# Swin layer norms: POOL's power -1/2 moved from 128x8 statistics to 128x512 spread variances

**Profile.** One profiled execution on the slowest core, in us unless ns is written; L12 is line 12 of the kernel. 1 busy time (PEld: TensorE's weight loads), 2 busy tenths in 40 slices (PEclk: granted clock), 3 DMA queues, 4 the chain that ended last, 5 costly groups with the idle time before them and its releaser, 6 DMA issues. The chain is left out here.

```text
span 6076.8 us, 106230 instructions
## 1 busy us (share of the span) xinstructions
PE 5592.6 (92%) x42656; PEld 2451.0 (40%) x42656; DVE 4286.6 (71%) x6781; ACT 3924.1 (65%) x4349; POOL 2596.5 (43%) x2260
## 2 busy tenths in 40 slices
PE   6999999999999978999999997999998799999566
PEld 2222222222222222222222223666665566666355
DVE  6666666666666638999999995766665566666477
ACT  4777777777777755777776773555554455555465
POOL 2565665666566641222112213555554455555000
PEclk9999999999999988999999997999998899999688
DMA  1110101011010012111111100000000111111243
GB/s 32 25 25 17 27 15 32 9 34 25 15 27 9 15 27 47 39 39 28 25 25 39 32 15 22 19 21 21 19 19 19 24 21 19 23 19 17 74 128 91
DMA packets 214412, 179.02 MB, mean 29 GB/s; under 512 B 175713, under 2 KB 178529, under 8 KB 204705
## 3 DMA queue, kind: packets, MB, share of 16 engines
q1 hardware_dynamic: 213920, 172.23, 12.8%
HBM read 112.78 MB, written 47.71 MB: 26 GB/s over the span
## 5 line engine op out<-in xcount | busy, mean ns | idle before, releaser
L214 POOL TENSOR_TENSOR a_sum_p<-a_sum_p,a_p 128x512 f32<-128x512 f32 x960 | 1231.4, 1283 | 733.1 <-ACT a_p L265 731.0
L265 ACT ACTIVATE a_p<-a_s_ps 128x1024 f32<-128x1024 f32 x1024 | 1042.2, 1018 | 435.1 <-PE a_s_ps L460 429.3
L714 DVE TENSOR_SCALAR_CACHE_REDUCE a_p<-a_s_ps 128x1024 f32<-128x1024 f32 x1024 | 1212.8, 1222 | 69.8 <-PE a_s_ps L778 39.8
L680 ACT ACTIVATE a_p<-a_p,a_nrow 128x4096 f32<-128x4096 f32 x256 | 949.8, 3711 | 412.9 <-DVE a_nrow L717 412.9
L473 PE MATMUL a_acc<-a_p,a_vt 128*64 128x512 f32 x4096 | 1104.2, 617 | 0.6 <-ACT a_accs L251 0.6
L790 PE MATMUL a_acc<-a_p,a_vs 128*64 128x512 f32 x4096 | 1000.8, 610 | 1.0
L345 DVE TENSOR_SCALAR_CACHE_REDUCE a_srow<-a_s_ps 128x1024 f32<-128x1024 f32 x512 | 626.5, 1224 | 345.7 <-PE a_s_ps L448 345.7
L355 DVE TENSOR_REDUCE a_mparts<-a_s_ps 128x1 f32<-128x1024 f32 x512 | 626.3, 1223 | 239.0 <-PE a_s_ps L448 239.0
L987 POOL TENSOR_TENSOR w_p<-w_p,w_nmx 128x1024 f32<-128x1024 f32 x256 | 486.7, 1901 | 568.8 <-DVE w_nmx L1120 568.8
L448 PE MATMUL a_s_ps<-a_ks,a_qs 96*128 96x512 f16 x2048 | 627.2, 388 | 17.7 <-DMA a_ks<-a_hb 12.9
L460 PE MATMUL a_s_ps<-a_qs,a_ks 97*128 97x512 f16 x2048 | 620.6, 385 | 2.6 <-DMA a_qs<-a_mrow 2.1
(11 more groups left out here) (167 smaller groups left out, 7453.0 us busy)
## 6 DMA issues: line engine op xcount, KB each, us to landing
bl_s<-bl_drow SPq DMA_DIRECT2D x8, 2048.0 KB, 7.2
a_xa<-x SPq DMA_DIRECT2D x8, 1024.0 KB, 7.5
a_xr<-x SPq DMA_DIRECT2D x16, 512.0 KB, 6.8
a_rden<-a_rrow SPq DMA_DIRECT2D x64, 128.0 KB, 2.9
after_attention<-a_res SPq DMA_DIRECT2D x64, 128.0 KB, 2.4
a_xa<-after_attention SPq DMA_DIRECT2D x8, 1024.0 KB, 7.5
a_xr<-after_attention SPq DMA_DIRECT2D x16, 512.0 KB, 8.5
a_qs<-a_packed SPq DMA_DIRECT2D x32, 256.0 KB, 4.7
```

What stands on the lines that cost most here:

```text
L214: e.tensor_tensor(sum_p[:, y], sum_p[:, y], p[:, kt % NP, CH:UQ], ALU.add).then_inc(addp_done, 1)
L265: e.activation(p[:, kt % NP], s_ps[:, slot_b(kt)].rearrange("p a n -> p (a n)"), ACT.Exp).then_inc(exp_done, 1)
L680: e.activation(p[:, s], p[:, s], ACT.Exp, bias=nrow[:, s:s + 1], accum_out=z[:, s:s + 1]).then_inc(exp_done, 1)
L714: e.tensor_scalar(p[:, s, c * PW:c * PW + PW], s_ps[:, c % 2].rearrange("p a n -> p (a n)"), 1.0, None, ALU.mult, ALU.max, accum_out=nm[:, ...
```

**Old kernel.**

| | before |
|---|---|
| median time | 6076.59 us |
| the profiled execution's own time | 6078.6 us |
| its span in the profile | 6076.8 us |
| TensorE matmul (PE) busy | 5592.6 us (92%) |
| TensorE weight load (PEld) busy | 2451.0 us (40%) |
| VectorE (DVE) busy | 4286.6 us (71%) |
| ScalarE (ACT) busy | 3924.1 us (65%) |
| GpSimd (POOL) busy | 2596.5 us (43%) |

**Reference program.**

```python
def layernorm(x, g, b, eps=1e-05):
    mu = x.mean(-1, keepdims=True)
    var = ((x - mu) ** 2).mean(-1, keepdims=True)
    return (x - mu) * jax.lax.rsqrt(var + eps) * g + b

t = layernorm(t, pe_g, pe_b)                  # once, ahead of the first block
for i, shift in enumerate((0, SHIFT)):        # two blocks
    # h = layernorm(x, n1g, n1b); window attention; x = shortcut + o
    # h2 = layernorm(x, n2g, n2b); x = x + gelu(h2 @ f1w + f1b) @ f2w + f2b
    ...
```

**Patch.** The sum of squares becomes one matmul with the same 128x128 matrix that takes the means, so that every channel's row holds its pixel's variance. ScalarE copies all 128x512 values with EPS added, POOL raises all of them to the power -1/2, and VectorE multiplies by that tile in SBUF. The spread by TensorE and its wait are gone; the counts of `norm_ps` go from three to two for each norm. The small second matrix `half_w` is no longer loaded.

```diff
-        half_w = sb("half_w", [128, 2])
-        minus_half = sb("minus_half", [128, 2])
+        minus_half = sb("minus_half", [128, 1])
-        var = sb("var", [128, 2, 4, 2])
-        rstd = sb("rstd", [128, 2, 4, 2])
+        var = sb("var", [128, 2, CH])
+        rstd = sb("rstd", [128, 2, CH])
...
             def power(st, n):
                 e.wait_ge(norms_done[st], n * 3 + 2)
-                e.tensor_tensor(rstd[:, st], var[:, st], minus_half[:].unsqueeze(1).broadcast_to([128, 4, 2]), ALU.pow)\
+                e.tensor_tensor(rstd[:, st], var[:, st], minus_half[:].broadcast_to([128, CH]), ALU.pow)\
                     .then_inc(rs_done[st], 1)
...
             def variance(st, n):
-                e.wait_ge(norm_ps[st], n * 3 + 2)
-                e.activation(var[:, st].rearrange("p a h -> p (a h)"), (lin_c[:] if st else lin_a[:, 0])[:, 0:8],
-                             ACT.Copy, bias=EPS).then_inc(norms_done[st], 1)
+                e.wait_ge(norm_ps[st], n * 2 + 2)
+                e.activation(var[:, st], lin_c[:] if st else lin_a[:, 0], ACT.Copy, bias=EPS).then_inc(norms_done[st], 1)
...
             def normal(st, n):
-                e.wait_ge(norm_ps[st], n * 3 + 3)
-                e.tensor_tensor(xn[:, st], xc[:, st], lin_c[:] if st else lin_a[:, 0], ALU.mult).then_inc(normv_done[st], 1)
+                e.wait_ge(rs_done[st], n + 1)
+                e.tensor_tensor(xn[:, st], xc[:, st], rstd[:, st], ALU.mult).then_inc(normv_done[st], 1)
...
-            def square_sums(st, n):
+            def square_means(st, n):
                 e.wait_ge(norms_done[st], n * 3 + 1)
-                bank = lin_c[:] if st else lin_a[:, 0]
-                for a in range(4):
-                    ins = e.matmul(bank[:, 2 * a:2 * a + 2], sq[:, st, a * 128:a * 128 + 128], half_w[:],
-                                   start=True, stop=True)
-                ins.then_inc(norm_ps[st], 1)
-
-            def spread(st, n):
-                e.wait_ge(rs_done[st], n + 1)
-                for a in range(4):
-                    for h in range(2):
-                        r = slice(64 * h, 64 * h + 64)
-                        bank = lin_c[r] if st else lin_a[r, 0]
-                        ins = e.matmul(bank[:, a * 128:a * 128 + 128], rstd[:, st, a, h:h + 1].broadcast_to([128, 64]),
-                                       ident[:], start=True, stop=True)
-                ins.then_inc(norm_ps[st], 1)
+                e.matmul(lin_c[:] if st else lin_a[:, 0], mean_w[:], sq[:, st], start=True, stop=True).then_inc(norm_ps[st], 1)
```

More of the change, by code:

```diff
@@ L910, in _swin @@
         loads = [(cols, "cols"), (wqk, "wqk2"), (wv, "wv2"), (vb, "vb2"), (wp, "wp2"), (w1, "w12"), (w2, "w22"),
-                 (mean_w, "mean_w"), (half_w, "half_w"), (ident, "ident"), (hmask, "hmask"), (rel, "rel"), (mask, "mask")]
+                 (mean_w, "mean_w"), (ident, "ident"), (hmask, "hmask"), (rel, "rel"), (mask, "mask")]
         NLOAD = 16 * len(loads)
@@ L1096, in centre @@
             def centre(st, n, src):
-                e.wait_ge(norm_ps[st], n * 3 + 1)
+                e.wait_ge(norm_ps[st], n * 2 + 1)
                 e.tensor_tensor(xc[:, st], src, lin_c[:] if st else lin_a[:, 0], ALU.subtract).then_inc(normv_done[st], 1)
             def normal(st, n):
-                e.wait_ge(norm_ps[st], n * 3 + 3)
-                e.tensor_tensor(xn[:, st], xc[:, st], lin_c[:] if st else lin_a[:, 0], ALU.mult).then_inc(normv_done[st], 1)
+                e.wait_ge(rs_done[st], n + 1)
+                e.tensor_tensor(xn[:, st], xc[:, st], rstd[:, st], ALU.mult).then_inc(normv_done[st], 1)
             def add_bias(n):
@@ L1336, in _ @@
                 if u == 0 and has_a and LA == 2:
-                    square_sums(0, a * LA)
+                    square_means(0, a * LA)
                 if u == 3 and has_a:
@@ L1350, in _ @@
                         first_mean(a)
-                if u == 2 and has_a:
-                    spread(0, a * LA + LA - 1)
                 if u == 2 and has_c:
-                    square_sums(1, c)
+                    square_means(1, c)
                 if quad(n):
@@ L1358, in _ @@
                     turn_o(c)
-                if u == 0 and has_a and LA == 2:
-                    spread(0, a * LA)
                 if u == 1 and has_c:
@@ L1363, in _ @@
                 if u == 1 and has_a:
-                    square_sums(0, a * LA + LA - 1)
+                    square_means(0, a * LA + LA - 1)
                 if u == 2 and has_a:
                     query_key(a)
-                if u == 2 and has_c:
-                    spread(1, c)
                 if u == 3 and b is not None and LA == 2:
```

**Predicted.** The prediction took POOL's in-order powers to bound the Swin stages: 160 x 79.1 = 12,660 us, less 240 us, plus some 100 us for colder matmuls, on 6,077 us: about 18,600 us, between 17,400 and 19,200.

**After the run.** The changed kernel takes 19383.64 us (median of 19382.21 and 19385.07) against 6076.59 us: 3.19 times as long, with a 95% interval of 3.178 to 3.193. That is 13,307 us more. The direction was as forecast; the time lies 784 us above the forecast 18,600 us and 184 us above the top of the range.

The account below looks back on a forecast made before the run.

Parts of the forecast that it names:

- The cost of a column: POOL's power in each norm: 157 ns per column, so 80.8 us for 512 columns, 79.1 us more than now.
- All of it reached the end: POOL works in order, so nearly all added power time reaches the end: 160 x 79.1 = 12,660 us.
- the removed matmuls: Square sums and spread on TensorE give way to one matmul: each norm's chain 1.5 us shorter, 240 us over 160.
- colder matmuls: TensorE's matmuls between the powers run colder, adding some 100 us.
- The forecast's strongest rival: POOL's 1645 ns mostly fixed, 512-column power about 2.7 us, TensorE keeps 2.7 us per norm: about 5,650 us; faster 0.04.

Follow-up runs that it names:

- longer fills: The changed kernel with 93, 96 and 93 unread constant matmuls, instead of 87, 91 and 89, keeping TensorE at work ahead of its waits for powers: 19083.99 us.

**Why the change cost 13,307 us, and why the forecast of 18,600 us was too low.**

**The main cause.** POOL's power costs time by the column, and the change gave it 512 columns instead of 8. One power went from 1.645 to 81.93 us, 160 of them by 12,845 us, of the 13,307 us that were lost. Two runs close in on it from both sides. With a multiplication in the power's place, and all else as changed, the kernel took 6038.5 us, 0.7% less than before. With the kernel before and only the power widened it took 19,177.8 us. Everything else in the change and all that follows from it makes up the other 462 us.

**The cost of a column was read rightly from two small sizes.** The forecast took 549 ns for one column and 1645 ns for eight, argued from undisturbed records that the difference is not waiting, and drew a line: 157 ns a column and 80.8 us for 512. Measured are 81.93 us, and 159.3 ns a column between 8 and 512. The extra 1.1 us is 1.4% of a power but makes 185 us over 160 of them (12,845 us against the 12,660 us of the forecast).

The Trainium skill, in "GPSIMD Engine Reference", section 3.1, puts a two-input elementwise operation at about 2.6 cycles for an element in each of its cores, at 1.2 GHz. An estimate from that page is 512 x 2.6 / 1.2 = 1.1 us for this tile. The trace agrees for plain arithmetic: 1.04 us for the multiplication and 1.28 us for additions of this size. The power is far outside it: 79 times the multiplication.

**All of it reached the end, as forecast.** POOL takes its list in order, and behind each power stand the masked keys (1.04 us each) and the subtraction of the maxima (1.90 us each), which the next quads need. VectorE waited 12,718 us for the powers, out of the 13,108 us that they lasted.

**The step that failed: that the removed matmuls would make each norm's chain 1.5 us shorter, 240 us in all.** The forecast took square sums of 1.0 us and a spread of 2.3 us away and put a matmul of 0.6 us and 0.5 us of ScalarE in. These terms add up to 2.2 us, not to 1.5; no reason stands for the difference. The sizes were off as well, because mean durations of matmuls that overlap were summed: the spread occupies TensorE for 1.09 us in the timeline, and the new matmul, recorded as two passes, takes 1.06 us. So TensorE saves 1.0 us a norm. And little of that became time: with a cheap multiplication in the power's place TensorE was busy for 166 us less in the two Swin stages, and POOL's own instruction was shorter than the power of before by 97 us over 160 norms, but the kernel took only 42 us less. What sets the pace of a chunk there stays open. Beside powers of 82 us the rest of the change even cost 206 us: 19,383.6 us with it, 19,177.8 us without.

**What turned that saving into a cost: TensorE's clock came back later behind the norm2 powers.** The 206 us lie in the stretches from the end of a norm2 power to POOL's next power: 233 us more there than with the power alone widened, and 25 us less everywhere else. In the shifted stage such a stretch took 29.8 us with the granted clock at 0.50 for the first 22 us; with the power alone widened it took 23.2 us, with the clock at 0.50 for 4.5 us. In the changed kernel with TensorE kept at work during the powers, by matmuls that nobody reads, the same stretch took 21.5 us where the clock stayed at 1.00, and 27.0 us where it fell. Why the clock comes back later without the spread stays open.

**VectorE's multiplication met POOL, and that cost time as well.** It used to read the spread from PSUM; now both its inputs lie in SBUF, and it starts together with POOL's next instruction. On average it takes 1.99 us instead of 0.69, 208 us over 160 norms, of which a part lies on the path. With POOL made to wait until the multiplication was done (behind the powers of pe and norm1) it took 0.69 us again, and the kernel 111 us less. Behind these powers the delay is paid for by the spread that is gone: the time from a norm1 power to POOL's next power is 3.83 us, against 4.12 us with the power alone widened.

The Trainium skill, in "SBUF — State Buffer", section "Who interferes with whom", says that a VectorE instruction with two SBUF inputs contends with a GpSimd instruction that reads SBUF, and that the order of issue decides which of the two blocks. The trace agrees: the multiplication, which started 0.06 us behind the subtraction, took 2.38 us instead of 0.69.

**The other term of wrong size: 100 us for colder matmuls.** During a power TensorE idles for some 80 us, and the work that follows began at the 1.2 GHz level: the granted clock was 0.62 over the 21 us around the stretch behind a norm2 power, and the scores at its start took 1.98 us instead of 1.09. With TensorE kept at work in this way until 1.6 to 1.7 us before the work behind a norm2 power, the clock stayed at 1.00 behind 34 of 58 norm2 powers, the stretch behind such a power fell from 18.1 to 12.4 us in the first stage, and the kernel took 19,084 us: 300 us less. In the other 24 stretches the clock still fell.

**The sum of the miss.** The forecast was 784 us too low: 185 us by the power's own size, 446 us by the rest of the change (206 us of cost where 240 us of saving stood), and 156 us by what the widened power brings beside its own time (19,178 - 6,077 - 12,845 = 256 us, where 100 us stood), less 3 us of rounding in the forecast. The runs with the power alone widened, with TensorE kept at work and with POOL held were each made once; seven runs of the kernel before lie within 11 us of each other. The clock was taken away in part (300 us of the 462, and an estimate of 120 us more for the stretches in which it still fell), the held-off multiplication behind two of the three norms (111 us). Together that is more than 462 us, which are also what is left after the removed spread has saved its part. The two were not taken away at once, and how the 462 us divide stays open.

**The forecast's strongest rival** was that most of the 1645 ns of a power on 8 columns is fixed, that one on 512 columns takes about 2.7 us, and that the kernel ends at about 5,650 us. It did not come about, and its time was wrong too: with an operation of 1.04 us in place of the power the kernel took 6038.5 us, as TensorE's saving is 1.0 us a norm and not 2.7, and little even of that became time.

**What to carry to other kernels.**

Before an operation is moved to a wider tile, look for two records of it at different sizes and take the slope between them: here 549 and 1645 ns for 1 and 8 columns gave the time of 512 columns within 1.4%, while the cost of other operations on the same engine said nothing about it. Keep a costly function on the smallest tile that holds the distinct values, and let a cheap engine spread the result. Price matmuls by the time from the first to the last of a group in the timeline, not by count times mean, and do not take the busiest engine's saved time for saved time: 166 us less of TensorE came to 42 us here. When an operand moves from PSUM into SBUF, look at what POOL starts at that moment.

**What the runs showed of the hardware that was not expected.**

- The power's time was the same for both kinds of data that were tried: 81,915 to 81,946 ns for 160 tiles of variances, and 81,917 to 81,947 ns where 504 of 512 columns held ones.
- The clock can fall in a short pause behind long work, and the pause alone did not decide it. Behind 68 us of full work at 1.00 TensorE idled for 3.43 us, the clock went to 0.50 in that pause and stayed there for 13.7 us; behind other norm2 powers of the same run, with the same pause, it stayed at 1.00. With longer fills and pauses of 1.63 to 1.69 us it stayed at 1.00 behind 34 norm2 powers and fell behind 24.
- How soon the clock comes back differs between kernels that do nearly the same work: some 4.5 us behind a norm2 power of the shifted stage where the spread came first, some 22 us where it was gone.
- An instruction can be three times as long because of an instruction on another engine that started 0.06 us earlier: 2.38 us against 0.69.
